# Indirect transfers of a graph-attention kernel without a bound on their indices

## The diff under test

All six indirect transfers of the kernel lose `bounds_check` and `oob_is_err`. A bound is a value in a register of GpSimd that is set in front of the transfer. The transfers, their order, their waits and their lanes are the same.

```diff
 # gather
                     pool.indirect_dma_start(
                         gath[:, un.slot(k), :], None, table[:, :],
-                        bass.IndirectOffsetOnAxis(ap=rec[:, k, 0:1], axis=0),
-                        bounds_check=N + PAD - 1, oob_is_err=False).then_inc(lane, 16)
+                        bass.IndirectOffsetOnAxis(ap=rec[:, k, 0:1], axis=0)).then_inc(lane, 16)
 # store
-                        part_out[:, :], row, out_sb[:, un.u % OUTS, :], None,
-                        bounds_check=NV * P - 1, oob_is_err=False).then_inc(lane, 16)
+                        part_out[:, :], row, out_sb[:, un.u % OUTS, :], None).then_inc(lane, 16)
...
-                        part_ml[:, :], row, ml[:, un.u, :], None,
-                        bounds_check=NV * P - 1, oob_is_err=False).then_inc(lane, 16)
+                        part_ml[:, :], row, ml[:, un.u, :], None).then_inc(lane, 16)
...
                     out_sb[:, un.u % OUTS, :], None,
-                    bounds_check=N - 1, oob_is_err=False, compute_op=ALU.add).then_inc(lane, 16)
+                    compute_op=ALU.add).then_inc(lane, 16)
 # deal
-                        stage[:, group.g % 2, i * group.W:(i + 1) * group.W], None,
-                        bounds_check=group.n * P - 1, oob_is_err=False).then_inc(lane, 16)
+                        stage[:, group.g % 2, i * group.W:(i + 1) * group.W], None).then_inc(lane, 16)
```

## What the kernel has to compute

```python
h = jnp.maximum(_layernorm(x, axis=-1), 0.0)
hW = (h @ W.T).reshape(n, H, D)
s_src = jnp.einsum('nhd,hd->nh', hW, a_src)
s_dst = jnp.einsum('nhd,hd->nh', hW, a_dst)
attn = s_src[:, None, :] + s_dst[None, :, :] + adj[:, :, None] * We[:, 0] + be
attn = jnp.where((adj > 0)[:, :, None], attn, -jnp.inf)
attn = softmax(leaky_relu(attn, 0.2), axis=1)
out = x + jnp.einsum('ijh,jhd->ihd', attn, hW).reshape(n, H * D) + h @ Wr.T + br
```

## Baseline

| | |
|---|---|
| median of 3 runs | 2426.29 us (2424.77 to 2431.86) |
| profiled execution | 2425.44 us |
| its span | 2423.7 us |
| VectorE (DVE) busy | 2063.7 us, 85% |
| GpSimd (POOL) busy | 1650.2 us, 68% |
| ScalarE (ACT) busy | 1073.3 us, 44% |
| TensorE (PE) busy | 988.9 us, 41% |

### Its profile

How to read it: one execution, slowest core, us unless ns; L and a number is a source line. 1 busy time by engine, 2 the same in 40 slices (tenths; PEclk the granted TensorE clock), 3 DMA queues, 4 the chain that set the end, 5 groups by cost and what they waited for, 6 DMA issues and landing times.

```text
span 2423.7 us, 24436 instructions
## 1 busy us (share of the span) xinstructions
PE 988.9 (41%) x3781; PEld 800.9 (33%) x3782; DVE 2063.7 (85%) x5513; ACT 1073.3 (44%) x4608; POOL 1650.2 (68%) x1928
## 2 busy tenths in 40 slices
PE   4766203232164435344262434244432354336153
PEld 3555202132143333233251334133432243235142
DVE  5899899999999999997788699998999998994122
ACT  2333104353275516436443654265354546456273
POOL 5444577657577657767777777677777777777775
PEclk9888656666576656656665776576666666667676
DMA  6444876767876787776767677877778787744433
GB/s 146 154 140 146 296 213 185 240 187 229 211 225 195 229 244 233 233 237 196 230 205 243 168 236 227 271 227 239 229 226 261 233 241 221 228 93 86 97 98 63
DMA packets 166645, 488.36 MB, mean 201 GB/s; under 512 B 35744, under 2 KB 54200, under 8 KB 166280
## 3 DMA queue, kind: packets, MB, share of 16 engines
q1 hardware_dynamic: 86088, 278.11, 35.5%
q0 software_dynamic: 80400, 208.74, 32.7%
HBM read 449.88 MB, written 36.83 MB: 201 GB/s over the span
## 4 chain that ended last, share of the span: by engine, by line
DMA 24%; issue 17%; POOL 12%; DVE 2%; ACT 1%; PE 1%; POOLq 0%; DVEq 0%; ACTq 0%
DMA arena<-table,arena 20%; POOL arena L599 10%; DMA out_dram<-w_all,arena 3%; DMA lists<-arena,rank 1%; ACT arena L1180 1%; POOL lists L628 1%; DVE work L750 1%; DVE work L761 1%; POOL out_dram L618 0%; PE banks L1315 0%; POOLq L599 0%; DMA arena<-lists 0%; DVE arena L916 0%; PE banks L1321 0%; DVE work L808 0%
## 5 line engine op out<-in xcount | busy, mean ns | idle before, releaser
L599 POOL DMA_INDIRECT arena<-table,arena x1253 | 1329.1, 1061 | 545.2 <-issue 335.9
L1315 PE MATMUL banks<-arena,ident 128*128 128x256 f32 x1554 | 484.7, 484 | 1289.5 <-DVE arena L916 1289.5
L1315 PEld LDWEIGHTS banks<-arena,ident 128*128 128x128 f32 x1554 | 383.8, 252 | 1385.5 <-issue 1107.1
L1180 ACT ACTIVATE arena<-arena,prob 128x32 f32<-128x32 f32 x3808 | 814.3, 307 | 2.2
L750 DVE FIND_INDEX8 work<-work,adj_sb 128x8 uint32<-128x502 f32 (+56 forms) x775 | 667.2, 865 | 0.0
L761 DVE MAX8 work<-adj_sb 128x8 f32<-128x502 f32 (+56 forms) x775 | 652.4, 856 | 0.0
L1175 ACT ACTIVATE prob<-pre 128x120 f32<-128x120 f32 (+21 forms) x67 | 21.8, 326 | 1120.3 <-DVE pre L900 1120.3
L1321 PE MATMUL banks<-arena,ident 128*128 128x256 f32 x952 | 245.3, 402 | 35.5 <-ACT arena L1180 35.3
L916 DVE TENSOR_TENSOR arena<-arena,prob 128x1024 f32<-128x1024 f32 (+8 forms) x169 | 222.5, 1366 | 0.0
L1321 PEld LDWEIGHTS banks<-arena,ident 128*128 128x128 f32 x952 | 183.2, 198 | 87.1 <-ACT arena L1180 63.8
L889 DVE TENSOR_TENSOR pre<-pre,arena 128x80 f32<-128x80 f32 (+23 forms) x81 | 21.7, 282 | 221.9 <-DMA arena<-table,arena 192.1
(11 more groups left out here) (127 smaller groups left out, 923.3 us busy)
## 6 DMA issues: line engine op xcount, KB each, us to landing
adj_sb<-in_adj_dram SPq DMA_DIRECT2D x505, 512.0 KB, 4.8
arena<-table,arena POOLq DMA_INDIRECT x1253, 4.1
table<-arena POOLq DMA_DIRECT2D x32, 264.0 KB, 2.6
arena<-in_x_dram SPq DMA_DIRECT2D x32, 256.0 KB, 3.0
resid<-arena POOLq DMA_DIRECT2D x32, 256.0 KB, 2.6
out_dram<-arena POOLq DMA_DIRECT2D x32, 256.0 KB, 2.8
adj_sb<-in_adj_dram SPq DMA_DIRECT2D x1, 1536.0 KB, 23.0
lists<-arena,rank POOLq DMA_INDIRECT x67, 4.3
```

What stands on the lines that cost most here:

```text
L599: pool.indirect_dma_start(gath[:, un.slot(k), :], None, table[:, :], bass.IndirectOffsetOnAxis(ap=rec[:, k, 0:1], axis=0), bounds_check=N ...
L1180: last = s.activation(g, g, ACT.Copy, scale=prob[:, b, k * H + h:k * H + h + 1])
L1315: last = m.matmul(ps_sum[:, u % 2, :], ident[:, :], gath[:, un.slot(k), 0:HD], start=(k == 0), stop=False)
```

## Forecast, written ahead of the run

After 330 us VectorE and GpSimd were taken to share the bound, from 2150 us GpSimd's instruction stream alone. 45 us from that last part plus 30 us from 330 to 2150 us made 75 us: 2350 us, range 2285 to 2427.

## On the chip

Faster: a run takes 2.7% less time than it did.

The kernel after took 2361.41 us (median of 8 runs, 2354.55 to 2369.73), the kernel before 2427.46 us (8 runs, 2423.24 to 2431.86): a ratio of 0.9729, with a 95% interval of 0.9711 to 0.9747. The profiled span went from 2423.7 to 2356.3 us, by 67.4 us.

A forecast was written before the change was run, and what follows sets the result against it.

The forecast's parts named there:

- what the gap is: Ahead of every indirect transfer on GpSimd: the 0.30 us gap is the register setting's and shrinks to nearly nothing.
- its strongest rival: The 0.30 us belongs to every indirect transfer, bound or not; time stays at 2426 us, perhaps 2435; same 0.15.
- The instruction stays at 1.00 us: GpSimd's gather instruction in the tail still takes 1.00 us after the change; only the gap ahead of it shrinks.
- The tail: From 2150 us, GpSimd's stream alone sets the pace: about 175 indirect transfers times 0.30 us, 52 us, 45 kept.
- The bulk: From 330 to 2150 us: GpSimd gets some 285 us back, VectorE has 128 us idle; 30 us counted.
- the forecast's limit: From 330 to 2150 us, VectorE has only 128 us idle to give, at least 70 us waits for gathered rows.
- The 285 us: Time GpSimd's stream was expected to get back from 330 to 2150 us by losing the register settings.
- waits for the landing of the transfer four before: Closer transfers meet these landings: tail cut from 52 to 45 us; from 330 to 2150 us much of the gap becomes waits.

## Afterwards

### Why the time came out near the forecast while two of its steps were wrong

**The main cause.** The 66 us (2427.46 to 2361.41, ratio 0.9729) have two sources, about equal. One is the bound itself: it makes GpSimd's preparation of a gather 0.05 us longer, 1.00 against 0.95 us, for 1,253 gathers. With the bounds kept and the register settings in front of the transfers taken away, the gather stayed at 1.00 us and the kernel took 2399.82 us, 0.986 of before. The other is the place of the register instruction between the wait for a lane and the transfer. With a late landing the register instruction is released first, and the transfer starts 0.78 us behind the landing in the median; without it, 0.26 us. With a register instruction put in front of each transfer and no bounds, the kernel took 2400.38 us, 0.9885 of before; with that instruction written ahead of the wait instead of behind it, 2355.52 us, 0.9703, no more than without it. The product of the two halves, 0.9862 x 0.9885 = 0.975, agrees with the measured 0.9729 within the intervals.

**The step that failed first: what the gap is.** The prediction read the 0.30 us in front of every indirect transfer as the register's, because two plain transfers follow each other without a gap. The gap is 0.30 us in the kernel after too, where no register is set; and in a run in which only every second transfer waited for lanes, the transfers without such a wait show it as well. No indirect transfer behind another went without it in any run. The prediction named this as its strongest rival, with no gain at all; that rival had the gap right and the end wrong. What the 0.30 us are stays open. The comparison of plain with indirect transfers changed more than the one thing it was read for.

**"The instruction stays at 1.00 us"** was wrong in the other direction: the preparation itself became shorter. The sequence is 0.05 us closer per gather, not 0.30. And the forecast looked for the register's cost in front of every transfer alone; that it delays the start behind a late landing was no term of its sum, and is half of the gain.

**The tail.** The forecast kept 45 us for the last stretch, where nothing but GpSimd's stream sets the pace. It gained 9 us from the 46th adding store on (2159.70 us before): 167 indirect transfers times 0.05 us is 8.4 us. The path was read rightly, the price of a transfer was six times too high.

**The bulk.** The forecast held VectorE's idle time for the limit there and counted 30 us; GpSimd's transfers came 58 us earlier by the 46th adding store. VectorE's waits for gathered rows fell by 67.9 us over the whole span: from 53.6 to 11.9 us between 330 us and that store, and the rest behind it. In one stretch the forecast's limit shows: from 1500 to 2000 us VectorE is busy 479 of 500 us in both kernels, and its instructions, 40 us earlier than before at 1500 us, are 40 us earlier at 2000 too. But this did not limit the end. GpSimd's transfers went on to gain there, from 41 us (at 1493 us) to 57 us (at 2033 us), as the ring of slots lets them run ahead of VectorE; and behind 2000 us, where VectorE waits for rows again, its lead grew from 40 to 66 us. The page of the kernel before pointed to it: the chain that ended last, which it follows back to 1025 us, puts 53% of the whole span on transfers, issue and GpSimd and 2% on VectorE. The run in which the lanes were waited for in pairs agrees: with 187 us more of the gathers' waits for landings on GpSimd, the kernel took 188 us longer than the kernel after. (The 285 us that the forecast had GpSimd get back in the bulk are not its own price times the transfers: 0.30 us for the 1,216 ahead of its last stretch are 365. No term of its sum hung on it.)

**What the forecast had right**: the direction, and that waits for the landing of the transfer four before would eat part of a closer sequence. The run with a register instruction and no bounds shows it: its gathers are busy 57.0 us less than before, the idle time ahead of them is 30.5 us more, and the span is 26.4 us shorter. That the total, 75 us forecast and 66 us measured, came so close is luck, two errors that cancelled: six times too much per transfer in the last stretch, and a bulk that gave nearly twice what was counted for it.

**Where the hidden half comes from.** A register instruction is 0.03 us in the trace, and is hidden behind the transfer ahead of it as long as its wait is over about 0.5 us before that transfer ends (an estimate: the 0.78 us from landing to start, less the gap of 0.30). Only with a later landing is it in the way, and then it delays the start by 0.5 us, not 0.03: from the register instruction to the gather's start 0.73 us of issue go by in the kernel before. What these 0.73 us are is not shown. The Trainium skill, Perfetto Trace Analysis, describes it so: by its section Per-engine timelines a sequencer-only instruction waits for its semaphores in the sequencer, which turns to the next instruction only when that one is done, while an instruction for GpSimd is decoded and put into a queue where it waits. The traces agree: 0.78 us from landing to start where the wait stands on the register instruction, 0.26 us where it stands on the transfer. They agree in the kernel after as well, where the lane wait of 343 transfers stands on a semaphore instruction of its own: such transfers still start 0.77 us behind a late landing, so a part of this cost is left in it. The same section of the Trainium skill advises timing GpSimd by the spacing of starts instead of the reported duration. Here both tell the same 0.05 us (1.30 to 1.25, 1.00 to 0.95).

### What to carry to other kernels

Look at what stands between a wait and the instruction that it is for: a cheap register or semaphore instruction there is hidden while the engine runs ahead, and delayed the start by 0.5 us at each late landing here, some 1.4% of the kernel; writing the register instruction ahead of the wait gave that back. A bound on the indices of an indirect gather is a price per transfer (0.05 us for 128 indices here), worth taking off only where the indices are known to lie inside. And before an engine's busy share is called the bound, see whose instructions the chain of waits goes through: with a ring of slots between two engines, one can be busy for 479 of 500 us while the other sets the end.

### What the runs showed of the hardware that was not expected

- A bound made GpSimd's part of a gather of 128 rows 0.05 us longer (1.00 against 0.95 us); an indirect store that accumulates took 1.62 us (median) with and without it.
- A transfer started 0.26 us after a late landing that it waited for itself, and 0.78 us after it where the wait stood on a register instruction in front of it, though that instruction is shown with 0.03 us; with a semaphore instruction in its place, shown with 0.02 us, it was 0.77 us.
- Between consecutive indirect transfers GpSimd had at least 0.30 us of idle time in every run, with or without a register instruction, a bound or a wait for a lane.
